# A graph-attention layer with its MLP on one core: x2 loads and stores issued by ScalarE in a DMA queue of its own, and an adjacency ring of three slots in place of four

**Trace summary.** The page is one execution under the profiler, slowest core; times in us unless marked ns, Lnnn a source line. Parts: engine busy times, 40 slices in busy tenths (PEclk is TensorE's granted clock), DMA queues, the critical chain, the costliest instruction groups (busy, mean ns, idle before and its releaser), DMA issues.

```text
span 1751.1 us, 27849 instructions
## 1 busy us (share of the span) xinstructions
PE 1662.7 (95%) x10350; PEld 1252.2 (72%) x10382; DVE 1528.4 (87%) x2375; ACT 1326.7 (76%) x1778; POOL 347.9 (20%) x350
## 2 busy tenths in 40 slices
PE   6977778999999999999999999999999999999998
PEld 5974435777777777777777777777777777777787
DVE  7869899998989999999999899999999998989822
ACT  3546588888888888888888888888888888888732
POOL 1130101222222121222221222221211222222222
PEclk9976589999999999999999999999999999999999
DMA  5515566565665666565656566566666565666410
GB/s 203 195 56 202 196 219 217 196 199 193 193 213 193 211 193 219 196 211 192 213 180 209 187 207 212 194 208 198 210 203 210 193 202 189 195 210 193 145 49 25
DMA packets 90977, 329.49 MB, mean 188 GB/s; under 512 B 11157, under 2 KB 11349, under 8 KB 88794
## 3 DMA queue, kind: packets, MB, share of 16 engines
q1 hardware_dynamic: 90842, 327.71, 56.5%
HBM read 310.86 MB, written 16.81 MB: 187 GB/s over the span
## 4 chain that ended last, share of the span: by engine, by line
PE 89%; DVE 6%; issue 2%; DMA 1%; ACT 1%; SPq 0%; DVEq 0%; POOLq 0%; POOL 0%; ACTq 0%; PEldq 0%
PE bank L915 22%; PE bank L899 21%; PE bank L837 13%; PE bank L838 13%; PE bank L847 8%; PE bank L797 3%; PE bank L880 3%; DVE arena L673 2%; PE bank L888 2%; PE bank L783 1%; PE bank L861 1%; DVE arena L663 1%; PE bank L910 1%; DMA arena<-in_fc_wt 1%; DMA arena<-in_adj_tiles 1%
## 5 line engine op out<-in xcount | busy, mean ns | idle before, releaser
L462 ACT ACTIVATE mpos<-arena 128x1024 fp32r<-128x1024 bf16 x512 | 543.0, 1061 | 286.2 <-PE bank L847 181.2
L673 DVE SCALAR_TENSOR_TENSOR arena<-arena 128x1024 bf16<-128x1024 int32 x512 | 694.1, 1356 | 22.9 <-DVE arena L685 7.1
L663 DVE TENSOR_SCALAR arena<-arena,negd 128x512 bf16<-128x512 f32 x1024 | 485.3, 515 | 74.6 <-ACT mneg L463 70.6
L463 ACT ACTIVATE mneg<-arena 128x1024 fp32r<-128x1024 bf16 x512 | 535.8, 1047 | 0.0
L837 PE MATMUL bank<-mpos,wpos 128*128 128x512 f32 x1024 | 456.6, 446 | 43.7 <-ACT mneg L463 25.2
L838 PE MATMUL bank<-mneg,wneg 128*128 128x512 f32 x1024 | 413.9, 404 | 0.0
L402 POOL TENSOR_TENSOR m_lo<-arena,m_hi 128x256 fp32r<-128x256 f32 x256 | 222.3, 868 | 900.2 <-ACT m_hi L481 899.2
L837 PEld LDWEIGHTS bank<-mpos,wpos 128*128 128x128 f32 x1024 | 199.6, 195 | 119.0 <-issue 38.4
L838 PEld LDWEIGHTS bank<-mneg,wneg 128*128 128x128 f32 x1024 | 200.7, 196 | 44.9 <-issue 14.4
L915 PE MATMUL bank<-fc_hi,m_hi 128*128 128x512 f32 x512 | 227.6, 445 | 3.0 <-PE bank L847 2.5
L915 PE MATMUL bank<-fc_lo,m_hi 128*128 128x512 f32 x512 | 201.5, 394 | 0.0
(11 more groups left out here) (112 smaller groups left out, 1590.7 us busy)
## 6 DMA issues: line engine op xcount, KB each, us to landing
arena<-in_adj_tiles SPq DMA_DIRECT2D x512, 512.0 KB, 3.5
xin<-in_x SPq DMA_DIRECT2D x16, 1024.0 KB, 4.9
arena<-in_x SPq DMA_DIRECT2D x32, 512.0 KB, 5.7
out<-arena SPq DMA_DIRECT2D x32, 512.0 KB, 5.5
arena<-s_dram SPq DMA_DIRECT2D x16, 256.0 KB, 4.7
arena<-in_fc_wt SPq DMA_DIRECT2D x2, 2048.0 KB, 9.4
arena<-in_w SPq DMA_DIRECT2D x1, 128.0 KB
arena<-in_w_t SPq DMA_DIRECT2D x1, 128.0 KB
```

The source lines that it names most:

```text
L462: act.activation(mpos[:, k % RM, :], src, ACT.Relu, scale=2.0).then_inc(masks, 1)
L463: act.activation(mneg[:, k % RM, :], src, ACT.Relu, scale=-2.0).then_inc(masks, 1)
L663: ins = dve.tensor_scalar(sign_ring[:, k % RS, u * BLK:(u + 1) * BLK], s_bc[:, ib % 2, :], negd[:, j:j + 1], 0.5, ALU.is_ge, ALU.subtract)
L673: dve.scalar_tensor_tensor(out=sign_ring[:, k % RS, :], in0=adj_ring[:, k % RA, :], scalar=0.0, in1=sign_ring[:, k % RS, :], op0=ALU.is_gt ...
```

**Timings so far.**

| | us |
|---|---|
| median of 3 runs | 1752.34 |
| lowest and highest | 1751.87, 1757.49 |
| the profiled execution | 1752.89 |
| its span | 1751.1 |
| busy PE (TensorE) / DVE (VectorE) / ACT (ScalarE) / POOL (GpSimd) | 1662.7 / 1528.4 / 1326.7 / 347.9 |

**Reference program.**

```python
h = layernorm(x, ln1_g, ln1_b)
Wh = h @ W                                   # 8192 x 64
e = leaky_relu(f_src[:, None] + f_dst[None, :], 0.2)   # f_src, f_dst: Wh @ a, in two halves
att = softmax(where(adj > 0, e, -9e15), axis=1)
x = x + (att @ Wh) @ fc_w.T + fc_b
h2 = layernorm(x, ln2_g, ln2_b)
return x + gelu(h2 @ fc1_w.T + fc1_b) @ fc2_w.T + fc2_b
```

**Patch.** The waits and the DMA issues of the x2 loads and stores move from SyncE's program to ScalarE's, where they stand behind the masks of their step. The store stands in step 37 of its half in place of 40, the load in step 8 in place of 11. The adjacency ring has three slots (12 KB per partition) in place of four (16 KB); the space freed is not used.

```diff
-RA = 4
+RA = 3
...
-STORE_AT = 40
-LOAD_AT = 11
+STORE_AT = 37
+LOAD_AT = 8
...
-        adj_ring = part(0, 16).bitcast(I32).rearrange("p (r n) -> p r n", r=RA)
+        adj_ring = part(0, 4 * RA).bitcast(I32).rearrange("p (r n) -> p r n", r=RA)
...
@@ SyncE, loop over k @@
-                for n, c in halves(k):
-                    b, half = divmod(n, NS)
-                    rows = slice(half * TS, (half + 1) * TS)
-                    if c == STORE_AT:
-                        sp.wait_ge(y_made, n * TS + 2 * TS)
-                        sp.dma_start(out[b, :, rows], x2[half]).then_inc(out_done[half], 16)
-                    if c == LOAD_AT:
-                        if n == 0:
-                            sp.wait_ge(stage2_read, 2)
-                        if b > 0:
-                            sp.wait_ge(out_done[half], b * 16)
-                        sp.dma_start(x2[half], x[b, :, rows]).then_inc(x_in[half], 16)
...
@@ ScalarE, loop over k @@
                 if k < STEPS:
                     mask_pair(k)
                 b, e = epilogue_step(k)
+                for n, c in halves(k):
+                    ib, half = divmod(n, NS)
+                    rows = slice(half * TS, (half + 1) * TS)
+                    if c == STORE_AT:
+                        act.wait_ge(y_made, n * TS + 2 * TS)
+                        act.dma_start(out[ib, :, rows], x2[half]).then_inc(out_done[half], 16)
+                    if c == LOAD_AT:
+                        if n == 0:
+                            act.wait_ge(stage2_read, 2)
+                        if ib > 0:
+                            act.wait_ge(out_done[half], ib * 16)
+                        act.dma_start(x2[half], x[ib, :, rows]).then_inc(x_in[half], 16)
```

**Effect.** Change in run time: +0.32%.

| | us |
|---|---|
| changed kernel, median of 20 runs | 1756.43 (1752.89 to 1764.57) |
| kernel before, median of 20 runs beside them | 1751.80 (1748.23 to 1759.76) |
| ratio | 1.0032, 95% interval 1.0021 to 1.0044 |
| profiled execution of the changed kernel | 1764.37, span 1762.5 |

The change costs 0.32%, 5.6 us (3.7 to 7.7), by the ratio; the medians lie 4.6 us apart. The profiled execution is one of the slowest of its 20, so its span is not to be set against 1751.1 as it stands. It has to be taken apart by landmarks.

A forecast was written before the change was run, and what follows sets the result against it. The prediction took TensorE to bound the steady stage, busy 1291.4 of 1304.0 us. It added 2.1 us for the later start-up weight load to 1752.3, giving about 1754.4 us, range 1748 to 1765.

The forecast's parts named there:

- the steady stage cannot gain and would not lose: Steady stage: TensorE busy 1291.4 of 1304.0 us, so at most 12.6 us to gain; three slots still cover a 3.5 us landing.
- ScalarE can carry 64 issues out of its slack: Steady stage: 64 issues at 0.38 us cost ScalarE about 24 us, against 230 us to spare.
- the weight load goes out one step, 2.06 us, later: Start-up: fc1 weight load waits behind an adjacency load released by mask 7, not mask 6; 2.1 us added.
- this lateness is the mechanism: Start-up: the later fc1 weight load, on the chain of waits, is what reaches the path, adding 2.1 us.
- The strong case for a clear loss: x2 transfers beside adjacency loads: 64 delays of 2 us, 128 against 97 us VectorE slack, 1784 us; slower had chance 0.27.
- The sum: Whole kernel: 1752.3 us plus 2.1 us for the later fc1 weight load, about 1754.4 us.
- "same": Whole kernel: the outcome of no faster or slower time, given chance 0.64, beside 0.09 faster and 0.27 slower.

**Why the prediction came out nearly right, and what it left out.**

The main cause: with three adjacency slots SyncE can ask for a tile only one step later, and the 2 MB fc1 weight load, which stands behind such a request in its program, goes out one step later too, 26.4 us after the first mask in place of 24.4. VectorE then stands still for these weights 3.39 us in place of 1.12. The stretch from the first mask to mask 11, the first behind the load, takes 38.55 to 39.15 us in the four traces with three slots and 36.4 to 36.9 in the three with four slots and the load in its place: 2.1 us. With four slots and only the load one step later it takes 38.47 us.

- *That the steady stage cannot gain and would not lose.* Right. From mask 90 to the last of the 512 masks the kernel takes 1257.87 to 1257.90 us with and without either half of the change. Three slots make VectorE wait 1.5 us in all for adjacency tiles there.
- *That ScalarE can carry 64 issues out of its slack.* Right: with the queue moved and four slots kept the kernel took 1752.47 us beside 1752.57 for the kernel before, ratio 0.9997 (0.9980 to 1.0014). An issue takes 0.36 us (store) or 0.33 us (load) in ScalarE's program, together 22 us, where 24 had been reckoned. They find room in a ScalarE that waits for TensorE 168.7 us in that stage.
- *That the weight load goes out one step, 2.06 us, later and VectorE waits that much longer.* Right in place, and nearly in size: the load went out 26.42 us after the first mask in place of 24.36, which is the 2.06 us, and the stretch grew by 2.25 us in the first pair of traces, by 2.1 on average. Doing only this, a load one step later with four slots, lengthened it by 1.6 us against the first trace of before, with a wait of 2.70 us, and took 1756.29 us, 3.7 above the kernel before.
- *That this lateness is the mechanism.* Right for the changed kernel, but not the whole of what a lost slot does. When ScalarE issued the weight load at 22.5 us, earlier even than before, with three slots kept, the stretch did not get shorter (38.79 us) and the kernel took 1755.48 us: VectorE now waited 3.30 us for two adjacency tiles behind the 2 MB. The Trainium skill says in "DMA: Bandwidth & Descriptors", section "Issuing engines are not separate DMA queues", that transfers run on the same 16 DMA engines and interleave, whichever engine started them. The trace agrees: with the load in another queue mask 9 waited 2.73 us for its tile. Whether a fourth slot would have spared those 3.30 us was not run.
- *The strong case for a clear loss, 2 us for each of 64 x2 transfers and 1784 us in all.* It did not come. The adjacency tiles land in 3.5 us as before, the x2 transfers in 5.2 and 5.5 us, and the steady stage is as long as before. (Its terms, 1752.3 and 31 us, add up to 1783.)
- *The sum, +2.1 us and 1754.4 us.* The time, 1756.4, lies in the range, and a change of 0.32% is the "same" that was given 0.64. But the sum is short: the medians say +4.6 us and the ratio +5.6 (3.7 to 7.7); with the changed kernel run again they say +4.2 and +4.6 (1.0026 of 1751.85; 2.6 to 6.5). What fell short is that the sum ended at one term, the later weight load, which measured 2.1 us as forecast.

What the runs show of the rest: from the first mask to mask 90 the two traces of the changed kernel are 3.6 us above the two of before on average (272.5 against 269.0), 2.1 of them up to mask 11 and 1.5 behind it. With the queue alone moved that stretch takes 270.3 us. The 1.5 us are no more than single traces differ by there. The timed executions add that the changed kernels run more often at a lower clock. The mean granted clock of an execution was 0.973 of full speed or more in 54 of 78 executions with four slots and the load in its place, and in 16 of 68 with three slots or the later load. The medians are 1751.4 and 1754.5 us for executions at 0.973 or more, and 1752.8 (7 executions) and 1756.3 us for those at 0.969 or less. An estimate from these: about 3 us of the loss are there at equal clock, and somewhat under 1 us goes with the lower clock. Why the clock is lower there no run shows, and about 1 us between the traces and the medians stays open. The wandering start of a trace, 127.8 to 136.6 us up to the first mask, is no part of it, because all of it arises before the first request for an adjacency tile, the first point at which the programs differ.

One place where the clock costs time was seen in detail. In the first trace of the changed kernel VectorE's mask of step 46 begins 3.20 us after that of step 45, in the kernel before 2.05 us after it, and the granted clock goes with it. The stretches are the same ten us of work, before and then changed (columns as in the steady-stage rows above).

```profile
262.00:272.00 10.00, 8.16 (x39) 3.81 (x37) 9.43 (x15) 8.00 (x9) 1.50 (x1) 0.93 0.59 184
```

```profile
272.40:282.40 10.00, 8.28 (x23) 4.26 (x23) 8.38 (x15) 7.01 (x9) 1.48 (x1) 0.56 0.60 194
```

TensorE had 0.93 of its clock before and 0.56 after, near its lower level of 1.2 GHz, so the same time held 23 matmuls in place of 39. ScalarE then waited for it and VectorE for ScalarE:

```profile
279.35 1.06 ACT L450 ACTIVATE mpos<-arena 128x1024 fp32r<-128x1024 bf16 x1 [2.99 <-PE bank L847]
```

```profile
281.39 0.88 DVE L663 TENSOR_SCALAR arena<-arena,negd 128x512 bf16<-128x512 f32 x2 [1.06 <-ACT mneg L451]
```

In a second trace of the changed kernel the clock in that stretch was 0.83 and the step was absent, so it differs from execution to execution. It is in three of the five traces with three slots or the later load and in none of the three others, which are too few to say that the program has no part in it.

**What to carry to other kernels.**

A ring that is deep enough for the steady stage can be too shallow for the start-up. Taking a slot away also moves every transfer that stands behind a ring request in the same engine's program, here a 2 MB load that went out 2.06 us later. Look for the largest of them first; breaking it up was not tried here. To read a change of a few us in 1750, cut both traces at the same piece of work, and first at the point where the programs begin to differ: 8.2 of the 11.4 us between the first two traces were made ahead of it. Take a second trace of each kernel before a difference in a wandering stretch is given a cause, and compare the granted clocks of all timed executions. An issuing engine with 230 us of slack took 64 issues of 0.35 us each with nothing to be measured in the time (ratio 0.9980 to 1.0014).

**What the runs showed of the hardware.**

The 2 MB load was no faster in a queue of its own: it took 11.2 us to land in ScalarE's queue, with adjacency loads beside it. In SyncE's queue VectorE began on its data 9.9 us after the issue in the kernel before and 10.1 in the changed one. A 512 KB tile asked for just behind such a load is late in either case. In the kernel before tile 22, asked for after the fc2 load of 193.86 us, was used at 204.22, and the longest landing of a tile was 10.4 us where the median is 3.5.

A mask of 1.23 us took 5.53 us, at the same place in both kernels, while GpSimd ran one subtraction of two SBUF tensors. These are the changed kernel's timeline rows of VectorE and GpSimd:

```profile
218.92 5.53 DVE L673 SCALAR_TENSOR_TENSOR arena<-arena 128x1024 bf16<-128x1024 int32 x1
```

```profile
217.95 5.42 POOL L377 TENSOR_TENSOR fc_lo<-arena,fc_hi 128x2048 fp32r<-128x2048 f32 x1 [83.11 <-DVE fc_hi L627]
```

The mask ended 1.1 us after GpSimd did (224.45 and 223.37), as if it had run only then. The Trainium skill, "GPSIMD Engine Reference", section "Specifications", says that GpSimd shares its SBUF interfaces with VectorE and contends with instructions that have two SBUF inputs, which this mask has. No run here took the GpSimd operation away, so the link is read from the overlap alone.
